# Layer-norm variances as eight groups of 14 rows by 224 tokens, an early root, and x loaded in two halves

### Which function is being tuned?

```python
def _layernorm(x, axis=-1, eps=1e-05):
    m = jnp.mean(x, axis=axis, keepdims=True)
    v = jnp.var(x, axis=axis, keepdims=True)
    return (x - m) / jnp.sqrt(v + eps)

x = x + _L0_attn_ref(_layernorm(x), ...)             # linear attention
x = x + _L0_xattn_ref(_layernorm(x), ctx, ctx, ...)  # cross-attention, 1500 keys, 16 heads
x = x + _L0_ffn_ref(_layernorm(x), ...)              # 8 experts, the best 2
x = x + _L1_attn_ref(_layernorm(x), ...)             # retention
x = x + _L1_xattn_ref(_layernorm(x), ctx, ctx, ...)  # cross-attention
x = x + _L1_ffn_ref(_layernorm(x), ...)              # feed-forward with gelu
```

### What was edited?

- The variances stand as eight groups of 14 equal rows by 224 tokens, 112 partitions by 224 columns of one bank. Eight accumulated matmuls write them; the weights of each are 112 columns of a table that is zero but for 14 columns of 1/128, shifted for each group. Root and reciprocal work on 112x224.
- Each chunk is spread by two matmuls of 224 columns instead of one of 448.
- GpSimd writes the table into the room of `outs`, at the start and again after each cross-attention, which uses that room.
- ScalarE takes a root of one element at the start of each norm, ahead of the squares.
- The 1/128 matrix is loaded first under a semaphore of its own, and x in two halves. In the first norm TensorE and VectorE wait for these, and for the other weights later; ScalarE waits for the other weights ahead of the norm as before.

```diff
@@ -59,6 +59,8 @@
 
 
 DOUBLES = (slice(0, 2), slice(2, 4))
+VROWS = UW // GROUPS
+SPREAD = VROWS * GROUPS
 SUMS_AWAITED = ((1, 1),)
 
 FIRST_BANKS = (2, 3, 7)
@@ -133,6 +135,7 @@
         outs = sb("outs", D, 2, UW)
         num = sb("num", D, 2, N)
         bias_out = sb("bias_out", D, 1)
+        early = sb("early", 1, 1)
         turned = sb("pT", D, KT * UNITS * UW)
         pT = turned[0:KW, :].rearrange("p (u t q) -> p u t q", u=UNITS, t=KT)
 
@@ -147,7 +150,7 @@
 
 
         cen, sq = room(D, ROWS), room(D, ROWS)
-        rstd = sq[:, :CW]
+        rstd = sq[0:UW, :GW]
         shared = used[0]
 
         qT, oT = room(D, ROWS), room(D, ROWS)
@@ -186,12 +189,14 @@
         def bank(i):
             return ring[:, i, :] if i < 3 else turned_scores[:, i - 3, :] if i < 6 else sums if i == 6 else ring[:, 3, :]
 
+        group_mean = outs[:].rearrange("p r q -> p (r q)")[:, :SPREAD + UW - VROWS]
+
         def cs(c):
             return slice(c * CW, (c + 1) * CW)
 
 
         S = {n: sem(n) for n in (
-            "x_in", "w_self0", "w_cross0", "w_moe", "w_self1", "w_cross1", "w_ffn",
+            "x_in0", "x_in1", "w_first", "table_ready", "w_self0", "w_cross0", "w_moe", "w_self1", "w_cross1", "w_ffn",
             "mean_ready", "cen_ready", "sq_ready", "var_ready", "std_ready", "rstd_ready", "wide_ready", "xn_ready",
             "proj_ready", "x_updated", "dve_step",
             "a0_q", "a0_qmin", "a0_qexp", "a0_qdone", "a0_xs", "a0_xs_free", "a0_k", "a0_kmin", "a0_kexp",
@@ -214,7 +219,7 @@
 
         S.update({n: sem(n) for n in (f"sums_done{r}{half}" for r, half in SUMS_AWAITED)})
         weights_of = {
-            "w_self0": ["ones_mean", "eps", "ident", "a0_wq", "a0_wk", "a0_wv", "a0_wo", "a0_bo", "one", "headmask"],
+            "w_self0": ["eps", "ident", "a0_wq", "a0_wk", "a0_wv", "a0_wo", "a0_bo", "one", "headmask"],
             "w_cross0": ["c0_wq", "c0_bq", "c0_wk", "c0_bk", "c0_wv", "c0_bv", "c0_wo", "c0_bo",
                          "fresh", "twist", "mask2", "zero", "own", "sel", "place", "unit"],
             "w_moe": ["m_wg", "m_bg", "m_w1", "m_b1", "m_w2", "m_b2", "rank", "pick"],
@@ -276,7 +281,10 @@
 
         @block.sync
         def _(sp):
-            sp.dma_start(x[:], d["xT"]).then_inc(S["x_in"], 16)
+            sp.dma_start(w["ones_mean"][:], d["ones_mean"]).then_inc(S["w_first"], 16)
+            for i in range(2):
+                half = slice(i * ROWS // 2, (i + 1) * ROWS // 2)
+                sp.dma_start(x[:, half], d["xT"][:, half]).then_inc(S[f"x_in{i}"], 16)
 
             def load(group):
                 for n in weights_of[group]:
@@ -384,9 +392,13 @@
                 for c in range(CHUNKS):
                     ready(c)
                     mm(bank(c)[:, :CW], w["ones_mean"][:], x[:, cs(c)], start=True, stop=True).then_inc(S["mean_ready"], 1)
+                pe.wait_ge(S["table_ready"], (k + 4) // 3)
                 for c in range(CHUNKS):
                     pe.wait_ge(S["sq_ready"], CHUNKS * k + c + 1)
-                    r = mm(bank(4)[32 * c:32 * c + 32, :CW], w["ones_mean"][:, 0:32], sq[:, cs(c)], start=True, stop=True)
+                    for g in range(2 * c, 2 * c + 2):
+                        first = SPREAD - VROWS * (g + 1)
+                        r = mm(bank(4)[0:UW, :GW], group_mean[:, first:first + UW], sq[:, g * GW:(g + 1) * GW],
+                               start=(g == 0), stop=(g == GROUPS - 1))
                 r.then_inc(S["var_ready"], 1)
                 if meanwhile is not None:
                     meanwhile()
@@ -394,8 +406,11 @@
                 for c in range(CHUNKS):
                     if c >= 2:
                         pe.wait_ge(S["xn_ready"], CHUNKS * k + c - 1)
-                    mm(bank(5 + c % 2)[:, :CW], w["ident"][:, 32 * c:32 * c + 1].broadcast_to([UW, D]), rstd[0:UW, :],
-                       start=True, stop=True).then_inc(S["wide_ready"], 1)
+                    for half in range(2):
+                        row = VROWS * (2 * c + half)
+                        r = mm(bank(5 + c % 2)[:, half * GW:(half + 1) * GW], w["ident"][:, row:row + 1].broadcast_to([UW, D]), rstd,
+                               start=True, stop=True)
+                    r.then_inc(S["wide_ready"], 1)
 
             def x_after(writes):
                 return lambda c: pe.wait_ge(S["x_updated"], writes + c + 1)
@@ -764,9 +779,8 @@
                         r = mm(bank(4 + c % 2)[:, :CW], w["f_w2"][:, f, :], hid[f], start=(f == 0), stop=(f == 3))
                     r.then_inc(S["f_y"], 1)
 
-            weights(pe, "w_self0")
-            pe.wait_ge(S["x_in"], 16)
-            norm(0, lambda c: None)
+            pe.wait_ge(S["w_first"], 16)
+            norm(0, lambda c: pe.wait_ge(S[f"x_in{c // 2}"], 16), lambda: weights(pe, "w_self0"))
             linear_attention()
             norm(1, x_after(0), lambda: first_keys(0))
             cross(0, 1)
@@ -783,11 +797,12 @@
         @block.scalar
         def _(act):
             def norm(k):
+                nc.scalar.activation(early[:], w["eps"][0:1, :], ACT.Sqrt)
                 for c in range(CHUNKS):
                     act.wait_ge(S["cen_ready"], CHUNKS * k + c + 1)
                     nc.scalar.activation(sq[:, cs(c)], cen[:, cs(c)], ACT.Square).then_inc(S["sq_ready"], 1)
                 act.wait_ge(S["var_ready"], k + 1)
-                nc.scalar.activation(rstd, bank(4)[:, :CW], ACT.Sqrt, bias=w["eps"][:]).then_inc(S["std_ready"], 1)
+                nc.scalar.activation(rstd, bank(4)[0:UW, :GW], ACT.Sqrt, bias=w["eps"][0:UW, :]).then_inc(S["std_ready"], 1)
 
             def linear_attention():
                 for c in range(CHUNKS):
@@ -1212,9 +1227,8 @@
                                            ALU.add).then_inc(S["x_updated"], 1)
 
             V.memset(qall[:].rearrange("p u q -> p (u q)").bitcast(F32), 0.0).then_inc(S["q_zero"], 1)
+            norm(0)
             weights(dve, "w_self0")
-            dve.wait_ge(S["x_in"], 16)
-            norm(0)
             linear_attention()
             norm(1)
             cross(0, 1)
@@ -1231,6 +1245,12 @@
         @block.gpsimd
         def _(pool):
             G = nc.gpsimd
+
+            def write_group_mean():
+
+                G.memset(group_mean[:, :SPREAD - VROWS], 0.0)
+                G.memset(group_mean[:, SPREAD:], 0.0)
+                G.memset(group_mean[:, SPREAD - VROWS:SPREAD], 1.0 / D).then_inc(S["table_ready"], 1)
 
             def linear_attention():
                 pool.wait_ge(S["xn_ready"], CHUNKS)
@@ -1320,6 +1340,7 @@
                         G.tensor_copy(ks[p], oT[:, bass.ds(i * GW, GW)]).then_inc(S["r_stage"], 1)
 
 
+            write_group_mean()
             G.memset(kstack[:].rearrange("p b u k -> p (b u k)").bitcast(F32), TWO_ONES).then_inc(S["constants"], 1)
             for p in range(2):
                 pool.wait_ge(S["constants"], p + 1)
@@ -1336,8 +1357,12 @@
             G.tensor_copy(ident16[:], w["ident"][:]).then_inc(S["constants"], 1)
             G.tensor_copy(twist16[:], w["twist"][:]).then_inc(S["constants"], 1)
             cross(0)
+            pool.wait_ge(S["fin_done"], B)
+            write_group_mean()
             retention()
             cross(1)
+            pool.wait_ge(S["fin_done"], 2 * B)
+            write_group_mean()
 
 
 def kernel(**inputs):
```

### What does the profiler show before the change?

One profiled execution on the slowest core, in us unless ns is written; L12 is line 12 of the kernel. 1 busy time (PEld: TensorE's weight loads), 2 busy tenths in 40 slices (PEclk: granted clock), 3 DMA queues, 4 the chain that ended last, 5 costly groups with the idle time before them and its releaser, 6 DMA issues.

```text
span 1876.7 us, 59931 instructions
## 1 busy us (share of the span) xinstructions
PE 1711.9 (91%) x25472; PEld 1184.2 (63%) x25472; DVE 1300.4 (69%) x2281; ACT 1199.0 (64%) x1777; POOL 870.6 (46%) x360
## 2 busy tenths in 40 slices
PE   6977999999999999986898868999999999999978
PEld 4735777777777777763443535777777777777663
DVE  5774777877777877864233466777778777787842
ACT  2135777777777777771333236777777777777753
POOL 3153666655566665520000345556666555666600
PEclk8887999999999999998999979999999999999999
DMA  3045555555555555530000064555555555555510
GB/s 92 1 99 126 133 137 150 142 145 146 131 132 151 146 142 146 135 96 1 0 0 33 4 147 116 149 140 131 136 151 143 145 146 131 131 147 147 127 35 20
DMA packets 80214, 207.86 MB, mean 111 GB/s; under 512 B 17560, under 2 KB 20640, under 8 KB 79904
## 3 DMA queue, kind: packets, MB, share of 16 engines
q1 hardware_dynamic: 80160, 207.07, 43.3%
HBM read 54.51 MB, written 0.92 MB: 30 GB/s over the span
## 4 chain that ended last, share of the span: by engine, by line
PE 44%; POOL 36%; ACT 11%; DVE 4%; issue 2%; DMA 1%; SPq 1%; POOLq 0%; ACTq 0%; DVEq 0%; PEldq 0%
POOL kT L1258 10%; POOL kroom L1266 10%; PE sums L499 9%; POOL kroom L1254 8%; POOL kroom L1262 8%; ACT kT L805 6%; PE turned L484 6%; PE ring L458 4%; PE ring L452 4%; PE ring L478 4%; PE sums L694 3%; ACT qstack L824 2%; PE turned L706 2%; ACT pT L818 1%; DVE pT L979 1%
## 5 line engine op out<-in xcount | busy, mean ns | idle before, releaser
L1054 DVE TENSOR_REDUCE bankmax<-ring 128x2 f32<-128x1000 f32 x768 | 893.8, 1196 | 275.1 <-PE ring L478 275.0
L818 ACT ACTIVATE pT<-turned 128x1344 f32<-128x1344 f32 x512 | 660.7, 1290 | 190.5 <-PE turned L484 181.9
L1254 POOL TENSOR_TENSOR kroom<-kT,w_zero 128x1500 bf16<-128x1500 f32 x64 | 171.9, 2686 | 526.3 <-ACT kT L805 526.3
L484 PEld LDWEIGHTS turned<-qstack,kstack 128*128 128x128 bf16 x6144 | 333.7, 99 | 125.5 <-issue 75.6
L484 PE MATMUL turned<-qstack,kstack 128*128 128x112 bf16 x6144 | 392.5, 214 | 18.3 <-ACT pT L818 17.9
L499 PE MATMUL sums<-pT,v 128*32 128x112 f32 x12288 | 351.1, 263 | 12.1 <-ACT qstack L824 5.4
L499 PEld LDWEIGHTS sums<-pT,v 128*32 128x32 f32 x12288 | 289.5, 111 | 89.2 <-issue 57.7
L478 PE MATMUL ring<-kstack,qstack 64*64 64x500 bf16 x3072 | 286.3, 394 | 51.5 <-DVE bankmax L1054 21.3
L458 PE MATMUL ring<-w_c_wv,ctx_room 128*128 128x128 f32 x1536 | 218.4, 286 | 3.0 <-DVE bankmax L1054 3.0
L824 ACT CAST qstack<-sums 2x224 bf16<-2x224 f32 (+1 forms) x512 | 171.3, 334 | 63.5 <-PE sums L491 60.5
L458 PEld LDWEIGHTS ring<-w_c_wv,ctx_room 128*128 128x128 f32 x1536 | 187.4, 193 | 18.2 <-issue 14.2
(11 more groups left out here) (210 smaller groups left out, 1378.2 us busy)
## 6 DMA issues: line engine op xcount, KB each, us to landing
kstack<-kroom SPq DMA_DIRECT2D x768, 187.5 KB, 3.7
ctx_room<-ctxT_dram SPq DMA_DIRECT2D x64, 750.0 KB, 5.4
qall<-cT SPq DMA_DIRECT2D x12, 336.0 KB, 5.8
kroom<-m_w_dram SPq DMA_DIRECT2D x1, 1024.0 KB
ctx_room<-m_w_dram SPq DMA_DIRECT2D x1, 1024.0 KB
x<-xT_dram SPq DMA_DIRECT2D x1, 896.0 KB, 4.6
outT_dram<-x SPq DMA_DIRECT2D x4, 224.0 KB, 1.9
kroom<-f_w_dram SPq DMA_DIRECT2D x2, 256.0 KB, 2.7
```

The source lines that it names most:

```text
L484: r = mm(turned_scores[0:KW, kt // TPC, kt % TPC * UW:(kt % TPC + 1) * UW], kstack[:, h, u, AT[kt]:AT[kt] + KW], qstack[h][:, u, :, :], st ...
L818: nc.scalar.activation(pT[:, u].rearrange("p t q -> p (t q)").rearrange("p (j c) -> p j c", j=KC), turned_scores[0:KW, :, :TPC * UW], ACT. ...
L1054: V.tensor_reduce(bankmax[:, at:at + 2, j], ring[:, banks, :KCW], AX.X, ALU.max).then_inc(S[f"max_done{i}{j}"], 1)
L1254: G.tensor_tensor(kpart[0], kT[:], zero(KEYS), ALU.add).then_inc(S["k_part0"], 1)
```

### How long did it take before?

| | |
|---|---|
| median of 3 runs | 1877.09 us (1875.69 to 1887.3) |
| profiled execution | 1878.61 us, span 1876.7 us |
| busy share of the span | TensorE 91%, VectorE 69%, ScalarE 64%, GpSimd 46% |
| granted TensorE clock, mean | 0.967 of full speed |
| reciprocals of the norms (VectorE), start | 16.12, 100.39, 868.80, 1025.98, 1071.67, 1841.39 us; 2.95 us each |
| roots of the norms (ScalarE) | 6, 633 ns each, each behind a table load of 1283 ns |
| table load of the third norm's root | 866.84 to 868.12 us |
| VectorE's first instruction, a memset of the queries' room | 2.31 to 8.34 us |
| first transfer of x | issued at 0.75 us, 896 KB, 4.6 us to landing |

### What did the forecast say?

The prediction took each norm's chain, engines working in turn, to be on the path unless something beside it ends later. Gains of 5.8 + 2.4 + 0.5 + 4 = 12.7 us gave 1864.5 us, range 1857 to 1872.

### Faster or slower?

Run time stayed within half a per cent, down by 0.37%.

The kernel takes 1874.1 us after the change (median of 18 runs, 1870.26 to 1876.66) against 1880.29 us before (18 runs beside them). The ratio is 0.9963, 95% interval 0.9947 to 0.9979: about 7 us, 4 to 10. The profiled execution took 1871.26 us, its span 1869.3 us, 7.4 us less than before.

A forecast was written before the change was run, and what follows sets the result against it.

The forecast's parts named there:

- the early table load: Third, fourth and sixth norms: root's table loaded in ScalarE's idle time, 0.30 us of the 1.9 us per norm.
- half of the slow clock's 1.6 us per norm: Spreading matmuls after TensorE's idling: slow clock costs about 1.6 us per norm; half counted back, 2.4 us in all.
- the reciprocal and the root: Third, fourth and sixth norms: with 224 columns, reciprocal from 2.95 to 1.55 us, root from 0.63 to 0.40.
- the start: First norm: VectorE's memset sets the start, centring and squares end some 2.2 us earlier; gain about 4 us.
- the second norm: Earlier cast of queries still waits for GpSimd's key split to end; 0.5 us for this and the fifth norm.
- The rival of slower weight loads: Sixteen more loads per norm, unhidden 3 us in each of six norms, ending near 1883 us; slower by over 1%: 0.03.

### Why the change gave about half of what was forecast

The change made the kernel 0.37% faster, some 7 us of 1880 (ratio 0.9963, 0.9947 to 0.9979), where 12.6 us were forecast. The main cause of the gain is the smaller reciprocal (2.95 to 1.55 us, on the path of the first, third, fourth and sixth norms) together with the earlier start (first norm 4.27 us shorter, its own reciprocal included); the main cause of the miss is that the variance sums, which the forecast left as they were, became 0.86 us longer in each norm. With that alone undone the kernel took 1865.5 us.

- **The step that failed: the sums were taken to end when they did, so that the early table load would be worth 0.30 us.** Before, each chunk's sum used 32 weight columns and wrote its own 32 partitions; eight matmuls of 448 columns took 2.33 us. In the change the sums use 112 weight columns and write one block of 112 partitions; they take 3.19 us, 16 x 0.19 and the tail, one behind the other. They end after the time at which a late table load would have ended, so the early load is worth nothing: without it the root started 5.28 us after the first centring, as with it. From the first centring to the reciprocal the later norms, but for the fifth, got 0.30 us longer instead of 0.53 shorter (0.30 for the table, 0.23 for the root). With the eight groups put into quarters of 32 rows, same columns and same reciprocal, the sums took 2.33 us again, the stretch was 5.00 us and not 5.76, and the kernel 1865.5 us, ratio 0.9909 (0.988 to 0.9938). The saving is one overlap: the matmuls of the first two quarters, whose squares were both done, started in pairs 0.01 us apart, while those of one quarter, like the sixteen of the one block, followed each other 0.19 us apart. The Trainium skill has this on its page "TensorE: Matmul & The Clock Gate", in "Why this matters for your kernels": small-M matmuls whose outputs lie at partitions 32j to 32j+32 fall into separate column groups of the array and run side by side. These traces agree: 2.33 us by quarters, 3.19 in one block, for equally many streamed columns.
- **A term mis-sized: half of the slow clock's 1.6 us per norm, 2.4 us in all.** TensorE's idle time fell from 4.00 to 2.13 us, but of these three norms the clock fell in the third and fourth all the same and stayed up only in the sixth. What came behind the reciprocal gained 0.12, 0.11 and 1.45 us beyond the reciprocal's own 1.40: 1.7 us. Weight loads are not the reason: with three matmuls more in the idle time and the same loads, the third and fourth norms took 11.55 and 11.54 us in place of 13.00 and 13.01. Which norm is hit also changes from kernel to kernel: without the early root, and with nothing added, the third took 11.54 us and the fourth 13.01. One profile does not fix the size of this term: a single norm more or less at the slow clock makes about 1.5 us.
- **Left out of the forecast: the clock in stages that the change does not touch.** In the profiled execution linear attention, experts and retention took 3.1 us longer (0.35, 1.10, 1.66), with unchanged instructions on TensorE; retention's granted clock went from 1.00 to 0.95, that of the experts from 0.94 to 0.93. The fifth norm's centring fell into a slow stretch too (granted clock 0.78; 7.43 us to the reciprocal where 5.46 stood). Over the kernel before, the change and four variants of it the experts took 143.0 to 147.0 us, with the old layout (142.96 and 146.95) and a layout of eight groups (143.01 and 146.95) at both ends, so their part is not the layout's; the two at 143.0 are the two without the early root. Retention took 31.47 us in both kernels with the old layout and 31.67 to 33.13 in the four with eight groups, and the fifth norm's slow stretch shows in the three with one block of 112 rows and in none of the others. One profile of each kernel does not settle whether the change brings any of this on.
- **Right: the reciprocal and the root** (forecast 1.55 and 0.40 us, measured 1.55 and 0.45).
- **Right in number, in part by luck: the start** (about 4 us forecast, 4.27 measured). VectorE's memset, whose end at 8.34 us did not move, did become what sets the first centring: it started at 8.26 us and not 9.60, with TensorE at work since 4.91. But the last square ended 1.87 us earlier (12.27, before 14.14) and not 2.2, and the longer sums left 1.57 us at the start of the reciprocal (14.55, before 16.12). The reciprocal gave 1.40, and the other 1.30 us came behind it, from a spreading that was less slow, which the forecast had not counted for this norm.
- **Half right: the second norm, whose gain GpSimd holds up.** The forecast let the earlier cast of the queries wait for the same end of GpSimd's key split. The cast did come just behind the start of GpSimd's third pass over the keys (105.66 after 105.53) and took 2.80 us where it had taken 1.27. But that end moved too: the longer sums hold back the key projections on TensorE, and the pass ended 17.22 us after the norm's first centring, before the change 16.65. The norm itself was 0.96 us shorter, yet the subtraction behind the cast started 17.50 us after the first centring where it had started 16.92 us after it, so nothing was gained up to there; with quarters of 32 rows it was 16.65 and 16.93. For this norm and the fifth together 0.5 us had been forecast. The Trainium skill's page "SBUF — State Buffer", in "SBUF: two separate sides", says that the port pair which VectorE and GpSimd share goes to whichever of them starts first, for the whole instruction, while an instruction of the other that needs the pair blocks; the trace agrees, the cast ending 0.24 us after the pass (108.46 and 108.22). In the fifth norm the cast started 0.09 us ahead of the pass and took 0.38 us. What that norm would have gained is hidden by the clock, above.
- **The rival of slower weight loads did not come about.** Loads of 0.18 to 0.19 us stand beside matmuls spaced 0.19 us apart, sums with loads of 0.11 us had the same spacing within a quarter, and the sixth norm, at a granted clock of 1.00, took 11.54 us, 2.56 less than before.

### What carries over to other kernels?

Before packing rows more tightly, look at what the producing matmuls lose: narrow outputs in separate quarters of 32 partitions overlapped here where both inputs were ready, and one block of 112 did not. Ask of each removed wait which one ends next; the table load was replaced by a wait for the sums that ended later. And read a small gain stage by stage, with the granted clock beside it, since stages with unchanged work moved by 1 to 5 us here; one profile in which a stage is quick does not show that the last edit made it so.

### What did the runs show of the hardware?

- TensorE's clock fell behind idle stretches of 2.1 to 2.3 us in some places and not in others of like length: in the change after 2.13 us in the third norm, and not after 2.12 us in the sixth; without the early root, not after 2.12 us in the third either. Retention has a wait of 2.28 us both before and after the change; the granted clock of the stage was 1.00 before and 0.95 after.
- Matmuls of 128x32 weights by 224 columns whose outputs lay in two quarters of 32 partitions started 0.01 us apart; in one quarter, or with 128x112 weights in one block, they started 0.19 us apart.
- ScalarE's first table load moved to 0.74 us with the early root, while the engine was still waiting for its weights; before, the load stood at 10.30 us, between the first centring and its square.
